# Self attention in 32 by 32 tiles of TensorE, and routing and shared expert in one stage

### Which function is being tuned?

```python
x = x + xattn(_layernorm(x), ctx, ctx)              # ctx: 257 rows a sequence, no projections
x = x + attn(_layernorm(x), wq, bq, wk, bk, wv, bv, wo, bo)
x = x + ffn(_layernorm(x), wg, shared_w1, shared_w2, expert_w1, expert_w2)

def attn(x, ...):                                   # within each sequence of 32 tokens
    q, k, v = x @ wq.T + bq, x @ wk.T + bk, x @ wv.T + bv          # 16 heads of 32
    scores = einsum('bthd,bshd->bhts', q, k) * 32 ** -0.5
    scores = where(x[:, :, 0] != 0, scores, -inf)   # mask on keys
    return einsum('bhts,bshd->bthd', softmax(scores), v).reshape(B, T, C) @ wo.T + bo

def ffn(x, ...):                                    # 64 experts, top 8, capacity 160
    shared_out = swiglu(x, shared_w1, shared_w2)    # FFN 1536
    w_topk, idx_topk = top_k(softmax(x @ wg.T), 8); w_topk /= sum(w_topk)
    # rank of each token in its expert's list; the first 160 are kept
    buf[expert, rank] = x[token]
    out = swiglu of each expert on its rows
    return shared_out + (out * weight, added back to the tokens)
```

### Which lines change?

Self attention: the queries are no longer spread; each matmul of the scores takes a 32 by 32 block (one head, one sequence) in its own row and column quarter of the array, 512 in all. The values are four matmuls of 128 by 32 weights for each group of heads, written straight into place. The output projection of tile t follows three tiles behind, and the value projection goes tile by tile as well. Transposes and query-key projections go by halves.

Stages c and d become one block. The shared expert's first chunks stand ahead of the ranks on TensorE; the splitting of the layernormed input goes by halves; normalising the weights and splitting the ranks is spread over chunks 1 to 5. The one-hot of 160 is replaced by one of 32 (rank modulo 32) and one of 5 (rank divided by 32), the second multiplied with the six values, in groups of four experts.

```diff
             def _(pe):
-                transpose_tiles(pe, ps, XN, ident, xn_ready, xt_psum, xt_copied)
-                pe.wait_ge(xt_copied, TT)
-                pe.wait_ge(w_in, 16 * 8)
...
-                    last = pe.matmul(ps[:, t % 2, c:c + SQ], Q[:, t % 2, b, g, :], KT[:, g, t * P + b * SQ:t * P + (b + 1) * SQ],
-                                     start=False, stop=(g == 3 and b == 3), skip_group_check=True)
...
+                    for g in range(G):
+                        for b in range(4):
+                            at = slice(t * P + b * SQ, t * P + (b + 1) * SQ)
+                            c = g * P + b * SQ
+                            for h in range(4):
+                                r = slice(32 * h, 32 * h + 32)
+                                last = pe.matmul(ps[r, t % 2, c:c + SQ], QT[r, g, at], KT[r, g, at],
+                                                 start=False, stop=(g == 3 and b == 3), skip_group_check=True)
+                    last.then_inc(s_done, 1)
...
-                    last = pe.matmul(ps[:, 4 + g, :], VV[:, t, g * P:(g + 1) * P], PT[:, t % 2, g, :, :].rearrange("p b n -> p (b n)"),
-                                     start=True, stop=True)
...
+                    for g in range(G):
+                        for h in range(4):
+                            r = slice(32 * h, 32 * h + 32)
+                            last = pe.matmul(ps[r, 3, g * P:(g + 1) * P].rearrange("p (b n) -> p b n", b=4),
+                                             VV[:, t, g * P + 32 * h:g * P + 32 * h + 32], PT[:, t % 2, g, :, r],
+                                             start=True, stop=True, skip_group_check=True)
+                    last.then_inc(pv_done, 1)
...
+                for half in range(2):
+                    for t in range(4 * half, 4 * half + 4):
+                        turn_tile(t)
+                    if half == 0:
+                        pe.wait_ge(w_in, 16 * 8)
+                    queries_keys(half)
+                for t in range(TT + 3):
+                    if t < TT:
+                        project_values(t)
+                        scores(t)
+                    if 1 <= t <= TT:
+                        turn(t - 1)
+                    if 2 <= t < TT + 2:
+                        values(t - 2)
+                    if t >= 3:
+                        project_out(t - 3)
...
-                def queries(t):
...
-                    for h in range(4):
-                        r = slice(32 * h, 32 * h + 32)
-                        act.activation(Q[r, t % 2, :, :, r].rearrange("p b g n -> p g b n"),
-                                       QT[r, :, t * P:(t + 1) * P].rearrange("p g (b n) -> p g b n", b=4), ACT.Copy).then_inc(q_ready, 1)
...
+                for t in range(TT + 4):
+                    if t >= 4:
+                        add_out(t - 4)
                     if t < TT:
+                        take_values(t)
+                        shift(t)
+                    if 2 <= t < TT + 2:
+                        take_attended(t - 2)
+                    if t < TT:
+                        normalise(t)
```

```diff
+            XN = ring[:, PAIR:PAIR + TT * D].rearrange("p (t d) -> p t d", t=TT)
+            XT = ring[:, 5 * UNIT:7 * UNIT].rearrange("p (g t) -> p g t", g=G)
...
+                sp.dma_start(wgs, wg).then_inc(wg_in, 16)
+                sp.dma_start(raw(0), shared[0]).then_inc(raw_in[0], 16)
+                sp.wait_ge(xn_ready, TT)
+                sp.dma_start(xn_dram.rearrange("(t p) d -> p t d", p=P), XN).then_inc(scratch_out, 16)
...
+                sp.wait_ge(xt_psum, TT)
+                sp.wait_ge(scratch_out, 16)
+                for i in range(1, LOW):
+                    sp.dma_start(raw(i), shared[i]).then_inc(raw_in[i], 16)
...
+                high_up(0)
+                for half in range(2):
+                    for t in range(4 * half, 4 * half + 4):
+                        copy_turned_tile(t)
+                    for k in range(G):
+                        tokens_high(k, half)
+                high_up(1)
+                act.wait_ge(shifted, 1)
+                act.activation(L, L, ACT.Exp).then_inc(exped, 1)
...
+                layernorm(dve, X, XN, mv, small, Tally(dve, ln_done), std_ready, xn_ready)
                 low_up(0)
+                for k in range(G):
+                    tokens_low(k)
                 low_up(1)
-                made = 0
+                shift_logits()
+                choose()
                 for n in range(2 * J):
                     if 1 < n + 1 < 2 * J:
                         low_up(n + 1)
+                    if n == J + LAG:
+                        add_shared(0)
                     product(n)
                     low_down(n)
                     low(n)
-                    while made < NE and made_at(made) == n:
-                        onehot(made)
-                        made += 1
-                    if n == taken_at(0) + 1:
+                    if n == 1:
+                        rank()
+                    if n == 2:
+                        weights_of_chosen()
+                    if 3 <= n < 6:
+                        weight_part(n - 3)
+                    if n == 4:
+                        split_rank()
+                    if 0 <= n - FIRST < NG:
+                        onehot(n - FIRST)
+                    if n == FIRST + 3:
                         read_lists(0, 4)
...
+                pe.wait_ge(wg_in, 16)
+                for half in range(2):
+                    for t in range(4 * half, 4 * half + 4):
+                        turn_tile(t)
+                    for t in range(4 * half, 4 * half + 4):
+                        logits(t)
                 for n in range(2 * J + LAG):
                     if n < 2 * J:
                         up(n)
-                    if n in GROUP_AT:
-                        list_rows(GROUP_AT[n])
+                    if n == 1:
+                        ranks()
+                    if 0 <= n - FIRST - 1 < NG:
+                        list_rows(n - FIRST - 1)
                     if n >= LAG:
                         down(n - LAG)
-                    if n in GROUP_AT:
-                        list_slots(GROUP_AT[n])
+                    if 0 <= n - FIRST - 1 < NG:
+                        list_slots(n - FIRST - 1)
```

The one-hots and the list matmuls:

```diff
-                    dve.tensor_tensor(OH[:, m % NOH, :, :],
-                                      iota[:, :].rearrange("p (o n) -> p o n", o=1).to_broadcast([P, TT, CAP]),
-                                      RK[:, m, :].rearrange("p (t o) -> p t o", o=1).to_broadcast([P, TT, CAP]),
-                                      ALU.is_equal).then_inc(oh_ready, 1)
...
+                    dve.tensor_tensor(OHh[:, :, :], numbers(NH), wide(RHI, NH), ALU.is_equal).then_inc(oh_parts, 1)
+                    dve.tensor_tensor(OHl[:, g % 2, :, :], numbers(32), wide(RLO, 32), ALU.is_equal).then_inc(oh_ready, 1)
+                    dve.wait_ge(oh_parts, g + 1)
+                    dve.tensor_tensor(OHs[:, g % 2, :, :, :],
+                                      OHh[:, :, :].rearrange("p b (h o) -> p b h o", o=1).to_broadcast([P, 4 * TT, NH, 6]),
+                                      WS[:, es, :, :].rearrange("p e t (o v) -> p (e t) o v", o=1).to_broadcast([P, 4 * TT, NH, 6]),
+                                      ALU.mult).then_inc(oh_ready, 1)
...
-                            last = pe.matmul(ps[32 * c:32 * c + 6, 3, 0:CAP], WS[:, e, t, :], OH[:, e % NOH, t, :],
-                                             start=(t == 0), stop=(t == TT - 1), skip_group_check=True)
+                            last = pe.matmul(ps[32 * c:32 * c + 6 * NH, 3, 0:32],
+                                             OHs[:, g % 2, TT * c + t, :, :].rearrange("p h v -> p (h v)"),
+                                             OHl[:, g % 2, TT * c + t, :], start=(t == 0), stop=(t == TT - 1),
+                                             skip_group_check=True)
```

More of the change, by code:

```diff
@@ L443, in _ @@
                         for i in range(2):
-                            dst = bank()
+                            n = 8 * half + 2 * o + i
+                            if n >= 4:
+                                pe.wait_ge(q_copied if i == 0 else k_copied, n // 2 - 1)
                             for k in range(G):
-                                last = pe.matmul(dst, W[:, i, k, o * P:(o + 1) * P], XT[:, k, cols], start=(k == 0), stop=(k == G - 1))
-                            last.then_inc(proj_psum, 1)
@@ L448, in _ @@
[L448 to L457, removed]
-                    last = pe.matmul(ps[:, t % 2, c:c + SQ], Q[:, t % 2, b, g, :], KT[:, g, t * P + b * SQ:t * P + (b + 1) * SQ],
-                                     start=False, stop=(g == 3 and b == 3), skip_group_check=True)
-                    if g == 3 and b == 3:
-                        last.then_inc(s_done, 1)
+                                last = pe.matmul(ps[:, 2 + n % 4, :], W[:, i, k, o * P:(o + 1) * P], XT[:, k, cols],
```

(118 more changed lines are left out.)

449 lines of the change are left out of this document (194 added, 255 removed).

### What does the profiler show before the change?

The page is one execution under the profiler, slowest core; times in us unless marked ns, Lnnn a source line. Parts: engine busy times, 40 slices in busy tenths (PEclk is TensorE's granted clock), DMA queues, the critical chain, the costliest instruction groups (busy, mean ns, idle before and its releaser), DMA issues.

```text
span 2751.2 us, 46792 instructions
## 1 busy us (share of the span) xinstructions
PE 2619.9 (95%) x18658; PEld 1870.1 (68%) x18658; DVE 1879.1 (68%) x2000; ACT 1435.6 (52%) x1943; POOL 559.9 (20%) x542
## 2 busy tenths in 40 slices
PE   6869985989899999999999999999999999999997
PEld 5754644767577777777777677777767777766775
DVE  7761466767478768787766786886666666656675
ACT  5632323322466656666655665665555555544563
POOL 3410002000122222232222222222222222212211
PEclk9989897999999999999999999999999999999999
DMA  6750003223689989998988898998878888877792
GB/s 203 219 175 0 0 1 129 102 85 130 244 316 351 368 316 348 367 359 330 344 306 304 316 359 313 361 359 313 302 282 301 304 299 304 312 259 281 291 349 79
DMA packets 122332, 714.17 MB, mean 260 GB/s; under 512 B 15489, under 2 KB 15617, under 8 KB 46273
## 3 DMA queue, kind: packets, MB, share of 16 engines
q1 hardware_dynamic: 102048, 665.96, 63.1%
q0 software_dynamic: 20000, 44.06, 7.8%
HBM read 684.46 MB, written 25.49 MB: 258 GB/s over the span
## 4 chain that ended last, share of the span: by engine, by line
PE 74%; DVE 0%; issue 0%; POOL 0%; ACT 0%; POOLq 0%
PE ps L1479 16%; PE ps L1397 13%; PE ps L1395 13%; PE ps L1396 13%; PE ps L1426 5%; PE ps L1445 3%; PE ps L1457 3%; PE ps L1474 2%; PE ps L1476 2%; PE ps L1475 2%; PE ps L1383 1%; PE ps L1436 0%; PE ps L1386 0%; DVE e_WL L1273 0%; DVE e_YR L1311 0%
## 5 line engine op out<-in xcount | busy, mean ns | idle before, releaser
L1273 DVE TENSOR_TENSOR e_WL<-ring,e_WH 128x2048 fp32r<-128x2048 f32 x288 | 654.3, 2286 | 85.0 <-ACT e_WH L1195 85.0
L1395 PE MATMUL ps<-e_WH,e_XEh 128*128 128x512 f32 x1536 | 670.2, 436 | 3.6 <-DVE e_XEl L1295 3.6
L1397 PE MATMUL ps<-e_WH,e_XEl 128*128 128x512 f32 x1536 | 603.8, 393 | 0.0
L1396 PE MATMUL ps<-e_WL,e_XEh 128*128 128x512 f32 x1536 | 599.7, 390 | 0.0
L1195 ACT ACTIVATE e_WH<-ring 128x2048 fp32r<-128x2048 f32 x288 | 547.0, 1918 | 16.3 <-PEq L810 16.2
L1273 DVE TENSOR_TENSOR e_WL<-e_more,e_WH 128x2048 fp32r<-128x2048 f32 x160 | 364.5, 2286 | 83.2 <-ACT e_WH L1195 83.2
L1345 POOL TENSOR_TENSOR e_tick<-e_tick 128x1 f32<-128x1 f32 x126 | 107.4, 852 | 1487.6 <-PE ps L1386 1347.5
L1203 ACT ACTIVATE X<-ps 128x512 f32<-128x512 f32 x192 | 114.8, 598 | 502.3 <-PE ps L1397 502.3
L1281 DVE TENSOR_TENSOR X<-X,ps 128x512 f32<-128x512 f32 x192 | 131.5, 685 | 352.0 <-issue 289.3
L1479 PE MATMUL ps<-ring,X 128*128 128x512 f32 x768 | 348.6, 597 | 0.0
L1395 PEld LDWEIGHTS ps<-e_WH,e_XEh 128*128 128x128 f32 x1536 | 289.6, 189 | 83.9 <-issue 30.6
(11 more groups left out here) (205 smaller groups left out, 3684.5 us busy)
## 6 DMA issues: line engine op xcount, KB each, us to landing
ring<-in_experts SPq DMA_DIRECT2D x384, 1024.0 KB, 7.9
e_more<-in_experts SPq DMA_DIRECT2D x192, 1024.0 KB, 6.1
ring<-in_shared SPq DMA_DIRECT2D x12, 1536.0 KB, 6.6
a_K<-in_ctx_k SPq DMA_DIRECT2D x32, 514.0 KB, 5.2
a_V<-in_ctx_v SPq DMA_DIRECT2D x32, 384.0 KB
a_V<-in_ctx_v SPq DMA_DIRECT2D x32, 130.0 KB
X<-in_x SPq DMA_DIRECT2D x4, 512.0 KB, 5.0
xn_scratch<-c_XN SPq DMA_DIRECT2D x1, 2048.0 KB, 8.3
```

The costliest lines, as they stand in the source:

```text
L1273: dve.tensor_tensor(WL[:, at, :], unit(place(kind, n)), WH[:, at, :], ALU.subtract).then_inc(lo_done, 1)
L1395: pe.matmul(dst, h, wh, start=(k == 0), stop=False)
L1396: pe.matmul(dst, h, wl, start=False, stop=False)
L1397: last = pe.matmul(dst, l, wh, start=False, stop=(k == G - 1))
```

### How long did it take before?

| | |
|---|---|
| Median of the runs | 2742.61 us |
| Profiled execution, own time | 2753.15 us |
| Its span in the trace | 2751.2 us |
| TensorE busy | 2619.9 us (95%) |
| VectorE busy | 1879.1 us (68%) |
| ScalarE busy | 1435.6 us (52%) |
| Mean granted TensorE clock | 0.977 |

### Faster or slower?

Faster: a run takes 3.4% less time than it did.

The kernel with the whole change takes 2653.65 us (median of 4 runs, 2651.14 to 2659.85), beside 2746.98 us for the kernel before (4 runs, 2739.13 to 2755.12). The ratio is 0.9662, with a 95% interval of 0.9638 to 0.9686: 3.4% faster. The forecast was 2672 us, with a range of 2645 to 2700.

The account below looks back on a forecast made before the run. The prediction took TensorE to bound the stretch where the change acts, nearly always busy from the query projections on. Gains of 45 + 18 + 8 = 71 us gave 2672 us, range 2645 to 2700.

Parts of the forecast that it names:

- 45 us in self attention: From last query-key matmul to last output matmul: 137 us before, 92 us forecast, so 45 us gained.
- 18 us at the head of the feed-forward: Merged stage: first up matmuls about 25 us after the last output matmul, 46 us before; net gain 18 us.
- 8 us in the shared expert's chunks: One-hots from 91.6 to about 40 us of VectorE, list matmuls 11.6 us of TensorE, cheaper slot transposes: 8 us gained.
- a new stretch of 92 us: Self attention, last query-key to last output matmul: 27 + 27 + 15 + 5 + 10 + 8 = 92 us.
- 15 for scores: Self attention: 512 score matmuls of 32 by 32, allowed 30 ns each, take 15 us.
- 5 for values: Self attention: 128 value matmuls of 128 by 32 take 5 us.
- 8 for the last tile's chain: End of self attention: the last tile's chain adds 8 us to the stretch.
- The strongest rival: Self attention: 32 by 32 matmuls don't overlap, 0.25 us each, 128 us for 512; kernel 2785 us; chance of slower 0.02.
- TensorE would wait for the choice of experts after two chunks: Head of the feed-forward: after two chunks of the shared expert TensorE waits for the choice of experts; net gain 18 us.
- TensorE's own work in the 24 chunks stays, so 8 us: Shared expert's chunks: TensorE's own work there is unchanged, so cheaper one-hots, list matmuls and slot transposes gain only 8 us.

### Why was the prediction right, and which terms were off?

The change gained 3.4% (ratio 0.9662, interval 0.9638 to 0.9686): 2653.65 us where 2672 had been forecast. The forecast was the sum of three terms: 45 us in self attention, 18 us at the head of the feed-forward, 8 us in the shared expert's chunks. The main cause of the gain is the first, the new self attention, whose score and value matmuls are narrow and whose output projections fill the gaps between tiles: with it alone the kernel took 2701.97 us against 2742.57, 40.6 us of some 90. The direction and the split into three were right; the second and third terms were too small, and the first was reached by two errors that nearly cancel.

**Self attention, forecast 45 us.** The forecast set a new stretch of 92 us (27 and 27 for the projections, 15 for scores, 5 for values, 10 for transposes and mask, 8 for the last tile's chain) against the 137 us of the trace. Measured, the new stretch is 84.4 us: 29.1 and 29.3 us for the projections, 10.3 for the scores, 9.0 for the values, 8.3 for transposes and mask, and next to no chain, since the output projections of earlier tiles fill it (the groups overlap, so they add up to more than the stretch). With these put behind all tiles again, the chain came back, the stretch was 92.4 us and the kernel took 2663.43 us. The values were mis-sized since their matmuls have 128 columns and the cross attention's, taken as a measure, have 32: 70 ns a matmul, not 30 to 40. The scores came out at 20 ns a matmul, below the 30 allowed. That is in part luck: the 20 ns that the forecast took from the cross attention was a time for a record, and each fp32 matmul leaves two records, so the measure was 40 ns a matmul, and of another shape (96 by 32 weights, not 32 by 32). For the same reason the forecast spoke of 256 old score matmuls where there are 128, and counted twice as many projections and old values as there are. The old side of the sum was not hurt, as the old stretch was taken as a whole.

The old stretch was the second error. In the trace of the kernel before, the granted clock fell to 0.50 for some 20 us around 320 to 335 us. The same attention code at full clock took 125.6 us in a kernel that changed only the shared expert's stage, and 160.6 us in another execution that stayed at 0.50 for some 75 us; half the time at 0.50, 10 and 38 us, is about what they took on top (11.4 and 35.0). At full clock on both sides the stretch gains 41 us (125.6 to 84.4), which is what the median shows. The old scores are the part that lets the clock fall, as far as the runs tell: with only these put back in their wide form (128 by 128 weights for 32 columns), in the new order, the clock sat at 0.83 to 0.93 in a TensorE that was hardly ever idle, the stretch grew by 30 us and the kernel took 2690.6 us. By the mean clock of its windows 14 of these 30 us are the clock and 16 the work, an estimate. With the new attention, whole or alone, the clock stayed at 1.00 in the stretch; with the output projections put back behind all tiles it fell as well, but around 4.8 us in which TensorE was idle. The executions of each kernel with narrow scores differ by at most 9 us, where those of the kernel before run from 2739 to 2779 and those with only the adds moved from 2730 to 2767. Wide scores do not always let the clock fall: the four executions with the old attention and the new lists lie within 3.4 us, and the traced one held 1.00.

So of the 41 us at full clock, 8 are the order and about 16 the scores' shape. The shape of the values was not tried alone; that it is most of the other 17 us is argued from its group, 33.4 us of busy time in the old shape at full clock and 9.0 in the new.

The strongest rival, narrow matmuls that don't overlap at 0.25 us each, did not come true: 512 of them cover 10.3 us. The Trainium skill, "TensorE: Matmul & The Clock Gate", Part 3 on packing small matmuls, says that matmuls on different 32 by 32 tiles of the array run concurrently, with starts about 4 ns apart. The trace agrees that they overlap, with records of 193 ns; their starts lie wider, on average 10 ns a record and 20 ns a matmul.

**Head of the feed-forward, forecast 18 us net.** The first up matmul now comes 23.1 us after the last output matmul, 25 having been forecast; before it was 45.9. The forecast then took off about 3 us, as TensorE would wait for the choice of experts after two chunks. That wait did not show: VectorE ended the choice at 386.7 us, 9.2 us after the first up matmul, and TensorE was idle for only 0.2 us up to the first down matmul. The way from the first up to the first down matmul even became shorter, 23.8 us instead of 29.9, since the clock is up when the chunks start (1.00 against 0.92), and no list matmuls and no second wait for split weights stand between. With the new lists and the moved adds but routing still in its own stage, the way from the last output matmul to the last down matmul took 259.9 us; with the merge it takes 237.7, so the merge itself is worth 22 us.

**Chunks, forecast 8 us.** The step that failed is "TensorE's own work in the 24 chunks stays, so 8 us". The work of the shared expert did stay (389 ns a record and as many records both times), but the term left out an idle time of 8.9 us: before, VectorE added the first half of the output behind the product and the one-hots of chunk 15, and the 13th chunk's down matmuls waited for it. The new code does the adds first, a move by four lines that the forecast passed over. With that move alone in the old kernel, first up to last down fell from 238.2 to 228.6 us: 7.1 us of the wait, and the clock, which had been 0.83 in the 30 us around it. The narrow lists took another 15.2 us, to 213.4, as their matmuls stand in the queue of a full TensorE: 22.9 us of busy time in the old list groups (11.6, 4.5 and 6.8) and 11.2 in the new (6.0 and 5.2). Most of the rest is a second wait for split weights, 2.7 us, that went with them (13.9 us in two waits before, 11.2 in one); the rows show nothing else that the fall of VectorE's one-hots from 91.6 to 43.0 us brought.

So the terms, with self attention at full clock, are 41, 22 and 25 us, and 3 us from an earlier head of self attention (below): 91. The medians of the round that timed the whole change differ by 93.3 us; against the 2742.6 us of the later rounds it would be 89.

### What carries over to other kernels?

When TensorE is full, count its queue by the union of a group's records, not by their number or mean length: block-diagonal matmuls made narrow cost a third to a quarter here (32.0 to 10.3 us, 33.4 to 9.0 us), and the zero-filled buffer with its copies goes too. Before a trace's stretch enters a sum, look at the granted clock in it: the 137 us of the old code were 11 us above the 125.6 that it took at full clock. And a wait with a single long occurrence is often a matter of order in another engine's queue, worth reading before the larger parts of a diff.

### What did the runs show of the hardware that was not expected?

**The clock can fall under a busy TensorE.** With wide weights and 32 columns a matmul, the granted clock was 0.50 (1.2 GHz) for 20 to 75 us with 20.00 of 20.00 us busy by the records. The 14 us ahead of the fall had 1.1 us of idle time (12.88 us busy), but so had they, at 306 to 320 us, in the execution of the same code that kept 1.00. Narrow matmuls for the same scores kept it at 1.00, with 1.8 us of idle time in their stretch. What the chip reacts to in the wide ones, and why it does so in some executions only, was not tried. The Trainium skill, "TensorE: Matmul & The Clock Gate", section "What's actually happening", describes a monitor that sets the clock by how busy TensorE has been; by that rule these windows should have run at 2.4 GHz, and the measurement decides: being busy in the trace is not enough.

**A small VectorE instruction waits for a whole GpSimd memset.** At the head of self attention GpSimd zeroes its buffers while VectorE makes the layernorm's scale. The kernel before, in order of time (start, duration):

```profile
202.56 3.51 POOL L420 MEMSET b_Q<- 128x4096 f32 x1 [48.75 <-SPq L374]
202.60 3.50 DVE L86 TENSOR_SCALAR small<-mv 128x8 f32<-128x8 f32 x1 [0.55 <-PEq L153]
206.00 3.54 POOL L421 MEMSET b_PT<- 128x4096 f32 x1
...
206.67 0.17 DVE L89 TENSOR_TENSOR small<-small 128x8 f32<-128x8 f32 x1
...
207.07 2.50 DVE L91 TENSOR_SCALAR small<-small 128x8 f32<-128x8 f32 x1
```

Eight numbers a partition take 3.50 and 2.50 us, each until the memset beside it ends; at the head of cross attention, with no memset beside them, the same lines take 0.17 us. With one memset left in the new kernel the second wait is gone: 2.3 of the 2.8 us by which the first transpose comes earlier. In the kernel with wide scores, where both memsets run too, one instruction waited for both and took 7084 ns (min/median/max):

```profile
L85 DVE TENSOR_SCALAR small<-mv x3: 170/186/7084, 11.1 to 393.2; 128x8 f32<-128x8 f32 x3
```

The Trainium skill, "SBUF — State Buffer", section "SBUF: two separate sides", says that VectorE and GpSimd share a pair of ports that one of them holds for a whole instruction while the other is blocked. The rows agree for `tensor_scalar`; the `tensor_tensor` of 206.67 us ran through beside the second memset in 0.17 us, which fits the page's limits on which VectorE operations need the pair.

The same wait is still there at the head of the merged stage, where GpSimd fills the lists' constants, and it is the longer one:

```profile
359.43 4.24 DVE L90 TENSOR_SCALAR small<-small 128x8 f32<-128x8 f32 x1
361.65 1.99 POOL L1045 MEMSET WS<- 128x512 bf16 x1
```

TensorE waits 9.7 us there for the layernormed input, so about 4 of the 23.1 us between the last output matmul and the first up matmul are this one instruction; the kernel before has the same 4.25 us. What moving GpSimd's work away would gain was not tried.
